# A table that places the preparation of each block among the steps of a recurrence

**Profiler page.** How to read it: one execution, slowest core, us unless ns; L and a number is a source line. 1 busy time by engine, 2 the same in 40 slices (tenths; PEclk the granted TensorE clock), 3 DMA queues, 4 the chain that set the end, 5 groups by cost and what they waited for, 6 DMA issues and landing times. The chain is left out here.

```text
span 805.7 us, 9151 instructions
## 1 busy us (share of the span) xinstructions
PE 575.3 (71%) x2735; PEld 400.8 (50%) x2735; DVE 466.8 (58%) x1199; ACT 311.2 (39%) x610; POOL 550.9 (68%) x570
## 2 busy tenths in 40 slices
PE   4706999995576767786777877776780069999950
PEld 3603777774243435454444445554670047777740
DVE  6695212113674676888888888999869312121134
ACT  3512233262266744654636462431241022332620
POOL 1777777456068979899999989826307777775562
PEclk9999999998565898999999999999955569999985
DMA  9923545651403140405050422220301135456417
GB/s 313 405 81 116 156 141 155 183 146 38 108 0 88 30 118 1 115 4 118 1 118 12 106 53 66 66 53 0 96 9 46 49 114 166 133 164 184 140 36 212
DMA packets 79120, 83.35 MB, mean 103 GB/s; under 512 B 7540, under 2 KB 67619, under 8 KB 76000
## 3 DMA queue, kind: packets, MB, share of 16 engines
q1 hardware_dynamic: 70880, 66.49, 29.8%
q0 software_dynamic: 8192, 16.29, 5.9%
HBM read 53.90 MB, written 29.36 MB: 103 GB/s over the span
## 5 line engine op out<-in xcount | busy, mean ns | idle before, releaser
L1083 PE MATMUL att_ps_u<-att_Y_S,constants 128*128 128x256 f32 x256 | 91.2, 439 | 64.8 <-DVE att_Y_S L1648 63.8
L1083 PEld LDWEIGHTS att_ps_u<-att_Y_S,constants 128*128 128x128 f32 x256 | 39.8, 195 | 124.8 <-DVE att_Y_S L1648 122.9
L310 POOL DMA_INDIRECT dispatched_rows<-xnT,second_slot x64 | 62.3, 974 | 40.8 <-DVE second_slot L707 21.6
L319 POOL DMA_INDIRECT expert_outputs<-first_y,first_put_rows x64 | 63.7, 995 | 36.9 <-DVE first_y L807 20.0
L310 POOL DMA_INDIRECT dispatched_rows<-xnT,first_slot x64 | 62.4, 974 | 36.3 <-issue 18.9
L319 POOL DMA_INDIRECT expert_outputs<-second_y,second_put_rows x64 | 63.7, 995 | 34.1 <-DVE second_y L807 17.5
L586 ACT ACTIVATE second_hT<-second_bank 128x512 f32<-128x512 f32 x64 | 38.2, 597 | 100.3 <-PE second_bank L448 100.3
L1664 DVE TENSOR_TENSOR att_Y_S<-att_ps_u,att_K_bar 128x256 f32<-128x256 f32 x128 | 54.1, 423 | 39.2 <-PE att_ps_u L1083 37.3
L1083 PE MATMUL att_ps_o<-att_Z_S,constants 128*128 128x256 f32 x256 | 72.8, 383 | 0.0
L586 ACT ACTIVATE first_hT<-first_bank 128x512 f32<-128x512 f32 x64 | 38.2, 597 | 80.1 <-PE first_bank L448 80.1
L1666 DVE TENSOR_REDUCE att_ps_states<-att_Y_S 128x64 f32<-128x320 f32 x128 | 63.4, 495 | 4.4
(11 more groups left out here) (318 smaller groups left out, 1243.9 us busy)
## 6 DMA issues: line engine op xcount, KB each, us to landing
att_X_spread<-spread_columns SPq DMA_DIRECT2D x16, 1024.0 KB, 7.0
first_w<-in_L_ffn_w SPq DMA_DIRECT2D x32, 256.0 KB, 3.4
second_w<-in_L_ffn_w SPq DMA_DIRECT2D x32, 256.0 KB, 3.4
xnT<-expert_outputs SPq DMA_DIRECT2D x12, 512.0 KB, 6.7
dispatched_rows<-first_expert_rows SPq DMA_DIRECT2D x4, 1024.0 KB, 8.9
expert_outputs<-first_expert_rows SPq DMA_DIRECT2D x4, 1024.0 KB, 15.1
first_expert_rows<-dispatched_rows SPq DMA_DIRECT2D x16, 256.0 KB
second_expert_rows<-dispatched_rows SPq DMA_DIRECT2D x16, 256.0 KB
```

The lines of the kernel that those rows point to most:

```text
L310: nc.gpsimd.indirect_dma_start(out=g.xe_dram, out_offset=bass.IndirectOffsetOnAxis(ap=R.slot[:, k, t:t + 1], axis=0), in_=xn[:, t, :], in_ ...
L319: nc.gpsimd.indirect_dma_start(out=g.y_dram, out_offset=bass.IndirectOffsetOnAxis(ap=put[:, n:n + 1], axis=0), in_=y[:, u, j, :], in_offse ...
L1083: return nc.tensor.matmul(out, w, x, start=start, stop=stop, skip_group_check=not (start and stop))
```

**Starting point.**

| what | before |
|---|---|
| median of 3 runs | 805.52 us |
| the profiled execution, its time / its span | 807.52 us / 805.7 us |
| PE busy / DVE busy / ACT busy / POOL busy | 71% / 58% / 39% / 68% |
| first start of line 1648, last start of line 1666 | 257.6 us, 568.9 us |
| DVE line 1664 waiting for PE `att_ps_u` in 257.6 to 569.4 us | 37.3 us in 61 waits |
| granted PE clock, 190 to 257.6 us | 0.62 |
| granted PE clock, 257.6 to 305 us | 0.85 |
| granted PE clock, 346 to 384 us | 1.00 |
| POOL busy in 422 to 459 us | 34.30 of 37 us |

**Reference program.**

```python
x = x + 0.5 * ffn(layernorm(x))
# attention, per sequence b and head h, on n = layernorm(x):
q, k, v = silu(n @ Wq), l2_norm(silu(n @ Wk)), n @ Wv
gk = log_sigmoid(n @ Wf1 @ Wf2)
a  = k * -sigmoid(n @ Wgamma) * exp(gk)
for t in range(512):
    S = S * exp(gk[t])
    S = S + k[t] (x) (a[t] @ S + v[t])        # (x): outer product
    o[t] = q[t] @ S
x = x + layernorm_weighted(o * sigmoid(n @ Wog1 @ Wog2)) @ Wo
x = x + 0.5 * ffn(layernorm(x))
```

**Modification.** The fixed chunk numbers in the four engines' loops give way to a table. `PLACE` holds the chunk of each task, and `LATER` overrides it while block `i` runs: the tasks of `i = 0` are set one by one, those of `i = 1, 2, 3, 4` are moved by 4, 3, 2 and 1 chunks; a number of 16 or more lies in the next block's loop. `halves` writes the first half of X for the DMA before it copies X for GpSimd. For `i = -1` the halves stand at chunk 5 (7 before), ahead of the copies of B, and the gate, v and k of the next blocks stand behind the first steps (16 and 17). The solve of X is packed for `i = 0` to `3`, and the first product of line 1648 is formed in `i = -1`.

```diff
-        def late(i, part):
-            return {(0, "b"): 2, (1, "a"): 1, (1, "b"): 1}.get((i, part), 0)
+        PLACE = dict(k=0, silu_k=0, q=1, silu_q=1, norm0=3, norm1=4, norm3=5, root=6, gamma=9, sig_gamma=9, f=10, sig_f=10, decay=11,
+                     spread=11, kinv0=11, kinv2=12, make_k=13, v=15, og=13, gate=13, inverse=9,
+                     pa13=2, pa2=3, pb2=4, pb0=5, pb13=6, copy_A=3, Kbar=5, copy_B=6, copy_B13=7, halves=8)
+        def moved(by, **others):
+            return {n: PLACE[n] + by for n in ("pa13", "pa2", "pb2", "pb0", "pb13", "copy_A", "Kbar", "copy_B", "copy_B13", "halves")} | others
+        LATER = {
+            -1: dict(spread=8, halves=5, og=16, gate=16, v=17, make_k=16, norm0=4, norm1=4, norm3=4),
+            0: dict(k=2, silu_k=2, q=7, silu_q=8, norm0=5, norm1=6, norm3=7, root=8, pa13=4, pa2=5, copy_A=6, Kbar=7, pb2=9, pb0=10,
+                    copy_B=10, pb13=11, copy_B13=11, halves=11, gamma=12, sig_gamma=13, inverse=10, spread=13, f=13, sig_f=14, decay=14,
+                    kinv0=14, kinv2=15, make_k=16, og=16, gate=16, v=17),
+            1: moved(4, k=2, silu_k=2, q=3, silu_q=4, norm0=4, norm1=5, norm3=6, root=7, gamma=11, sig_gamma=12, spread=12, f=12, sig_f=13,
+                     decay=13, kinv0=13, kinv2=14, make_k=16, og=15, gate=15, v=16),
+            2: moved(3, k=1, silu_k=1, q=2, silu_q=2, gamma=10, sig_gamma=11, f=11, sig_f=12, decay=12, spread=12, kinv0=12, kinv2=13,
+                     make_k=14, og=14, gate=14),
+            3: moved(2, sig_gamma=10),
+            4: moved(1),
+        }
+        def due(i, c, task):
+            return [m for m in (i - 1, i) if NCH * m + LATER.get(m, {}).get(task, PLACE[task]) == NCH * i + c]
...
             def halves(j):
                 act.wait_ge(X_solved, j + 1)
                 wait(act, ZO_ready, j)
-                nc.scalar.activation(flat(X[:, :, :]), p2[0][:, :], ACT.Copy).then_inc(X_copied, 1)
                 for h in range(2):
+                    if h == 1:
+                        nc.scalar.activation(flat(X[:, :, :]), p2[0][:, :], ACT.Copy).then_inc(X_copied, 1)
                     wait(act, x_stored[h], 16 * j)
...
+                        if m == 0:
+                            root(3, slice(16, 32))
+                            silu_k(1)
+                            silu_q(1)
...
-            X_DENSE = {5: ((0, 0),), 6: ((0, 1),), 7: ((1, 0), (1, 1)), 8: ((2, 0), (2, 1))}
-            E2_FIRST = {0: (), 1: (), 2: (), 3: (), 4: (), 5: (), 6: (0, 1), 7: (2, 3)}
+            X_DENSE = {0: ((0, 0),), 1: ((0, 1),), 2: ((1, 0), (1, 1)), 3: ((2, 0), (2, 1))}
+            X_FIRST = {0: 7, 1: 8, 2: 7, 3: 6}
+            E2_FIRST = {n: () for n in range(7)} | {7: (0,), 8: (1,), 9: (2,), 10: (3,), 11: (4, 5), 12: (6, 7), 13: (8, 9)}
...
-                        form_E(i, c)
+                        if NCH * i + c:
+                            form_E(i, c)
...
+                        if m == 1:
+                            form_E(0, 0)
```

More of the change, by code:

```diff
@@ L1030, in exists, with due_b, due_j @@
             return 0 <= j < NBK
-        def late(i, part):
-            return {(0, "b"): 2, (1, "a"): 1, (1, "b"): 1}.get((i, part), 0)
+        PLACE = dict(k=0, silu_k=0, q=1, silu_q=1, norm0=3, norm1=4, norm3=5, root=6, gamma=9, sig_gamma=9, f=10, sig_f=10, decay=11,
[17 more added lines that the diff above has]
+            return [m for m in (i - 1, i) if NCH * m + LATER.get(m, {}).get(task, PLACE[task]) == NCH * i + c]
+        def due_b(i, c, task):
+            return [m + 2 for m in due(i, c, task) if exists(m + 2)]
+        def due_j(i, c, task):
+            return [m + 1 for m in due(i, c, task) if exists(m + 1)]
         def wait(eng, s, value):
@@ L1257, in _ @@
                         collect(i - 1, 1, c - 4)
[L1258 to L1288, removed]
@@ new lines, in _ @@
+                    for m in due_j(i, c, "og"):
+                        og_pass(m)
+                    for m in due_b(i, c, "v"):
+                        v_pass(m)
+                    for m in due_b(i, c, "k"):
+                        if m != 1:
+                            k_pass(m)
+                    for m in due_b(i, c, "q"):
+                        if m != 1:
+                            q_pass(m)
+                    for m in due_b(i, c, "norm0"):
+                        if m == 1:
+                            k_pass(m)
+                            q_pass(m)
+                        norm_pass(m, (0,))
@@ new lines, in _ @@
+                    for m in due_b(i, c, "norm1"):
+                        norm_pass(m, (1, 2))
+                    for m in due_b(i, c, "norm3"):
+                        norm_pass(m, (3,))
+                    for m in due_b(i, c, "gamma"):
+                        gamma_pass(m)
+                    for m in due_b(i, c, "f"):
+                        f_pass(m)
+                    for m in due_b(i, c, "kinv0"):
+                        kinv_pass(m, (0, 1))
+                    for m in due_b(i, c, "kinv2"):
+                        kinv_pass(m, (2, 3))
@@ L1289, in _ @@
+                    if i == -2 and c == 12:
+                        turn(2)
+                        turn(3)
+                    if i == 0 and c in (3, 8):
+                        turn(4 if c == 3 else 5)
+                    if i == 1 and c in (12, 14):
+                        turn(6 if c == 12 else 7)
                     if fills_at(i, c) is not None:
@@ L1294, in _ @@
                         keep_clock(BT * 4 if fills_at(i, c) is None else BT)
[L1295 to L1307, removed]
+                    for m in due_j(i, c, "pa13"):
+                        pa13_pass(m)
+                    for m in due_j(i, c, "pa2"):
+                        pa2_pass(m)
+                    for m in due_j(i, c, "pb2"):
+                        pb2_pass(m)
+                    for m in due_j(i, c, "pb0"):
+                        pb0_pass(m)
+                    for m in due_j(i, c, "pb13"):
+                        pb13_pass(m)
             for v in range(5, HD):
@@ L1411, in _ @@
                             x_to_bank(j, 0)
[L1412 to L1480, removed]
@@ new lines, in _ @@
+                    for m in due_j(i, c, "gate"):
+                        act.wait_ge(pass2, pass2_count(m, "og"))
+                        wait(act, o_ready, m - 2)
+                        nc.scalar.activation(flat(gate[:, m % 3]), p1[1][:, :], ACT.Sigmoid).then_inc(act2, 1)
+                    for m in due_b(i, c, "silu_k"):
+                        if m != 1:
+                            silu_k(m)
+                    for m in due_b(i, c, "silu_q"):
+                        if m != 1:
+                            silu_q(m)
@@ new lines, in _ @@
+                    for m in due_b(i, c, "root"):
+                        wait(act, inv_spread, m)
+                        function(ACT.Sqrt, norm[:, :, :].rearrange("p n h -> p (n h)"), p1[0][:, 0:4 * H], m, "norm")
+                    if i == -2 and c == 8:
+                        root(2, slice(8, 16))
+                    for m in due_b(i, c, "spread"):
+                        if m:
+                            spread_norms(m)
+                    for m in due_b(i, c, "sig_gamma"):
+                        wait(act, a_ready, m)
+                        function(ACT.Sigmoid, flat(sg[:, :, :]), p1[0][:, :], m, "gamma")
@@ new lines, in _ @@
+                    for m in due_b(i, c, "sig_f"):
+                        if m == 0:
+                            spread_norms(m)
+                        function(ACT.Sigmoid, flat(f[:, m % 2]), p1[1][:, :], m, "f")
+                    for m in due_b(i, c, "decay"):
+                        act.wait_ge(act1, act1_count(m, "f"))
+                        nc.scalar.activation(decay[:, m % 2, :, 0:1], f[:, m % 2, :, 0:1], ACT.Copy).then_inc(decay_begun, 1)
+                    if c == 12 and i == -2:
+                        normalise(1)
+                        columns(2)
+                        columns(3)
@@ new lines, in _ @@
+                    if c == 1 and i == 0:
+                        normalise(2)
+                    if i == 0 and c in (3, 8):
+                        columns(4 if c == 3 else 5)
+                    if c == 7 and i == 1:
+                        normalise(3)
+                    if i == 1 and c in (12, 14):
+                        columns(6 if c == 12 else 7)
+                    for m in due_j(i, c, "copy_A"):
+                        act.wait_ge(pass2, pass2_count(m, "pa13"))
+                        wait(act, X_solved, m)
+                        wait(act, Y_solved, m)
+                        spread_out(A, p2[1], 0, 1, -1.0)
+                        spread_out(A, p2[1], 3 * GR, 3, -1.0).then_inc(act2, 1)
+                        act.wait_ge(pass2, pass2_count(m, "pa2"))
+                        spread_out(A, p1[1], 0, 2, -1.0).then_inc(act2, 1)
+                        if m == 0:
+                            root(3, slice(16, 32))
```

(53 more changed lines are left out.)

**Effect.** The kernel now needs 1.5% more time.

The changed kernel takes 817.47 us (median of 4 runs, 817.28 to 818.34) against 805.36 us before (4 runs, 805.05 to 806.05): a ratio of 1.0151, 95% interval 1.0134 to 1.0169. It is 12.1 us slower. The profiled execution took 817.28 us, with a span of 815.4 us.

A forecast was written before the change was run, and what follows sets the result against it. The prediction took the recurrence, VectorE's three instructions and TensorE's sum following one another 128 times, to bound the kernel. Its terms summed as 5 + 7 - 4 = 8 us faster, so 797.5 us, range 790 to 803 us.

The forecast's parts named there:

- The first step comes about 5 us earlier: At the start: X's halves ahead of B's copies and the gate behind the first step bring the first sum about 5 us earlier.
- Head sums placed later find their inputs: In the first two blocks: TensorE's head sums, placed 2 to 6 chunks later, no longer hold up steps; 7 us gained.
- Later blocks run near their floor: In the blocks after the first two: steps already run near their floor, so the change gives nothing there.
- X's later round trip: At the starts of blocks 2 and 3: X solved later has less time for its DMA round trip; 4 us new waiting.
- The way to a slower time: X late some 4 us at the starts of blocks 1 to 4, taking back 12 us and more: 809 us; slower, chance 0.08.

**Why the prediction was wrong.**

I forecast 797.5 us, faster; the kernel took 817.47 us, slower. The main cause of the loss is the later copy of X that ScalarE makes for GpSimd, for which GpSimd waits 17.2 us in six waits where it had waited 2.9 us in four. With GpSimd reading a constant in place of X, and all else as changed, the kernel took 806.1 us, 0.33% over the kernel before; the change itself is 1.51% over it, so about 9.5 of its 12.1 us came back. With only the copies of X, GpSimd's and those for the DMA, moved 4, 3, 2 and 1 chunks later in the kernel before, GpSimd waited 32.0 us and the kernel took 832.95 us, 3.6% more. With the late rows for i = 1 to 4 and the later solve taken back GpSimd waited 4.0 us and the time was that of before (804.52 us, ratio 0.9998). What GpSimd waits for X and what the kernel loses go together.

- *The first step comes about 5 us earlier.* Right: TensorE's first sum began at 257.49 us instead of 262.76 us, with X's copy into the bank (where TensorE adds the step's sum to it) begun at 256.77 us instead of 262.02 us.
- *Head sums placed later find their inputs, which brings 7 us more in the first two blocks.* This term was too large. Block 1 started 8.1 us earlier than before; with 5.3 us of that from the first step, block 0 gave some 2.9 us. Block 1 gave nothing: it took 41.62 us against 41.57 us, its long waits exchanged for several shorter ones. (The head sums moved by 2 or 3 chunks against the kernel before, not by 2 to 6.) Nor did the lead last. The head sum of block 1 waited because GpSimd had not made its product; placing it later lets steps go ahead of it, but the next block needs the product all the same. With the late rows taken back, the step that had stood 3.08 us there in the kernel before stood 6.83 us, and of 7.5 us of lead at the start of block 1 the trace has 3.1 us left at block 2.
- *Later blocks run near their floor, and X's later round trip costs 4 us at the starts of blocks 2 and 3.* This is the step that failed. I priced the lateness of X only where it goes through the DMA. X has a second reader, GpSimd, through the copy that ScalarE makes in the same place. The profile before showed both that GpSimd was busy 34.30 of 37 us in a later block and that it waited almost nothing for this copy (0.57 us in block 4), so it had hardly any slack that a later copy could use. Its waits cost what the sum put at nothing: about 9.5 us, the time that came back when GpSimd did not wait for X. The wait that I did price measured 2.96 us of TensorE at the start of block 2 and nothing at block 3, and with ScalarE's wait for the DMA taken away altogether the kernel still took 815.67 us, against 817.47 us.
- *The way to a slower time: X late by 4 us at the starts of blocks 1 to 4, 809 us.* Right that late X was the danger, wrong in the path. Apart from those 2.96 us the losses are in the middle of blocks: in block 5, for example, TensorE stood 3.67 us for GpSimd's product and one step took 7.00 us.

Why the copy of X is so late is seen in block 1. The solve ended at 326.47 us (its last instruction starts at 326.14 us and takes 0.33 us). ScalarE, however, first had its work for a later block: a spread of norms at 327.37 us, a table load of 1.28 us, a sigmoid and a copy of columns. It wrote the first half of X at 330.43 us and copied X at 330.69 us, while GpSimd stood from 327.95 to 331.38 us. In blocks 1 to 4 the copy began 4.2, 3.2, 4.5 and 3.2 us after the solve's end, where it had begun 0.3 us after it in block 1 before and within 0.1 us in the others. In each of the four it now stands behind the sigmoid of gamma and its table load; in block 4 that sigmoid itself waited 3.24 us for TensorE (the solve's last instruction from DVE's timeline after, then ACT's):

```profile
446.73 0.33 DVE L1668 TENSOR_TENSOR att_ps_stage<-att_ps_stage,att_solve_term_x 128x128 f32<-128x128 f32 x1
...
448.21 1.28 ACT L1344 ACT_TABLE_LOAD   x1 [3.24 <-PE att_ps_stage L1110]
449.50 0.60 ACT L1344 ACTIVATE att_sig_gamma<-att_ps_stage 128x512 f32<-128x512 f32 x1
...
450.26 0.60 ACT L1407 ACTIVATE att_X<-att_ps_stage 128x512 f32<-128x512 f32 x1
```

No run put the copy ahead of the sigmoid with all else as changed.

What stays open: the kernel without GpSimd's wait for X is still 0.33% above before, and 8.6 us above the forecast. In its trace block 2 starts 7.5 us earlier than before (337.12 us), but block 6 no earlier (493.74 against 493.81 us), so the lead is lost in between without any wait for X on GpSimd. Its TensorE waits 3.16 us for the bank at the start of block 2, and GpSimd waits 6.5 us for copies of A; no run took these away together with the first.

**What to carry to other kernels.**

Before moving a producer later, list all its readers, and look first at the one on the engine with the fewest idle microseconds, even if that engine is not the one that carries the serial chain. Look also at what the producer's own engine does between the old place and the new one: one chunk later can mean behind a task that waits. Where tasks are tied to steps of a chain and the steps wait for the tasks, a wait on the busiest engine can be paid in each block, as here 8.94, 7.89, 7.29 and 6.28 us in four blocks when only the copies of X were moved. And a lead of the steps may last only as far as that engine has it too: with the late rows taken back, the steps' lead fell from 7.5 us to the 3.1 us that GpSimd had.

**What was not expected of the hardware.**

TensorE's granted clock fell after it had waited for GpSimd's products. In the busy times of four stretches of the changed kernel (start and end; us of the stretch; PE, PEld, DVE, ACT and POOL busy; granted clock; DMA share; GB/s), TensorE is busy 2.00 of 6 us while it waits for GpSimd, and in the next 6 us its granted clock is 0.52, close to its lower level of 1.2 GHz; then it is 1.00, the upper level of 2.4 GHz:

```profile
417.00:425.00 8.00, 7.02 (x24) 3.84 (x22) 6.25 (x15) 3.30 (x5) 7.69 (x9) 1.00 0.63 148
425.00:431.00 6.00, 2.00 (x9) 1.35 (x8) 4.08 (x10) 1.99 (x4) 5.76 (x8) 0.91 0.00 0
431.00:437.00 6.00, 5.88 (x17) 4.68 (x18) 1.74 (x4) 1.46 (x3) 5.77 (x8) 0.52 0.01 3
437.00:445.00 8.00, 6.35 (x25) 3.96 (x23) 7.21 (x17) 6.68 (x14) 7.13 (x9) 1.00 0.00 0
```

The head sums behind that wait took twice their time: four passes of 128x384 took 2.04 us at 431.12 us, and four of the same shape took 1.03 us at 324.37 us. Over 300 to 545 us the mean granted clock was 0.98 before, 0.91 after, and 0.97 with the change when GpSimd does not wait for X. How much of the loss comes through the clock was not measured apart.
